# Attention with top-2 experts on one core: order of the low parts, the last block's routing between expert tiles, and the second table in four pieces

**Trace summary.** The page is one execution under the profiler, slowest core; times in us unless marked ns, Lnnn a source line. Parts: engine busy times, 40 slices in busy tenths (PEclk is TensorE's granted clock), DMA queues, the critical chain, the costliest instruction groups (busy, mean ns, idle before and its releaser), DMA issues.

```text
span 809.6 us, 18256 instructions
## 1 busy us (share of the span) xinstructions
PE 738.6 (91%) x5534; PEld 701.0 (87%) x5535; DVE 565.7 (70%) x1424; ACT 416.0 (51%) x837; POOL 311.4 (38%) x453
## 2 busy tenths in 40 slices
PE   6888898998999999999999996868799999999995
PEld 5888898998999999999999896758698999899994
DVE  3587787776768686867686987776566666666663
ACT  3456565655556565656565775644234333433342
POOL 6125565444235150504050402533544444444434
PEclk9999999999999999999999998899999999999998
DMA  6101121121111010100010434621455444444443
GB/s 210 39 27 54 53 87 53 47 67 40 40 40 34 22 52 17 39 28 27 4 51 1 142 105 172 228 98 20 101 100 106 72 72 78 80 73 72 77 74 39
DMA packets 46122, 55.53 MB, mean 69 GB/s; under 512 B 4832, under 2 KB 41440, under 8 KB 45792
## 3 DMA queue, kind: packets, MB, share of 16 engines
q1 hardware_dynamic: 31664, 35.17, 14.2%
q0 software_dynamic: 13568, 18.90, 12.8%
q10 hardware_dynamic: 816, 0.53, 0.2%
HBM read 30.43 MB, written 24.15 MB: 67 GB/s over the span
## 4 chain that ended last, share of the span: by engine, by line
PE 72%; DVE 15%; issue 4%; ACT 4%; POOL 2%; DMA 2%; DVEq 1%; POOLq 0%; ACTq 0%; SPq 0%
PE ps L468 43%; PE ps L566 7%; PE ps L570 7%; PE ps L568 7%; PE ps L690 4%; DVE ring_lo L931 3%; PE ps L534 2%; DVE x L1018 2%; DVE stat L1029 1%; DVE pair_max L975 1%; DVE ring L1001 1%; POOL xg_rows L1426 1%; DMA wg_sb<-in_L_ffn_Wg 1%; DVE w_lo L931 1%; ACT x_early L752 1%
## 5 line engine op out<-in xcount | busy, mean ns | idle before, releaser
L566 PE MATMUL ps<-v_hi,p_hi 128*128 128x266 f32 x528 | 159.8, 303 | 25.6 <-DVE ring_lo L931 24.8
L1458 POOL DMA_INDIRECT out<-y_sb,xf x71 | 110.3, 1554 | 128.9 <-ACT y_sb L899 65.1
L468 PE MATMUL ps<-q_hi,xt_hi 128*128 128x256 f32 (+1 forms) x544 | 154.8, 285 | 0.1
L570 PE MATMUL ps<-v_hi,ring_lo 128*128 128x266 f32 x528 | 153.5, 291 | 0.0
L468 PE MATMUL ps<-q_lo,xt_hi 128*128 128x256 f32 (+1 forms) x544 | 153.4, 282 | 0.0
L468 PE MATMUL ps<-q_hi,xt_lo 128*128 128x256 f32 (+1 forms) x544 | 153.2, 282 | 0.0
L568 PE MATMUL ps<-v_lo,p_hi 128*128 128x264 f32 x528 | 152.9, 290 | 0.0
L566 PEld LDWEIGHTS ps<-v_hi,p_hi 128*128 128x128 f32 x528 | 102.3, 194 | 32.1 <-issue 17.8
L774 ACT COPY ring<-ps 128x512 f32<-128x512 f32 (+1 forms) x136 | 78.0, 573 | 67.9 <-PE ps L468 67.9
L931 DVE TENSOR_TENSOR ring_lo<-ring,p_hi 128x512 fp32r<-128x512 f32 (+1 forms) x136 | 97.6, 717 | 19.9 <-ACT p_hi L790 19.9
L468 PEld LDWEIGHTS ps<-q_hi,xt_hi 128*128 128x128 f32 x544 | 103.4, 190 | 0.3 <-ACT ring L774 0.3
(11 more groups left out here) (212 smaller groups left out, 1701.0 us busy)
## 6 DMA issues: line engine op xcount, KB each, us to landing
xf<-xg_rows SPq DMA_DIRECT2D x71, 130.0 KB, 2.4
w_lo<-in_L_ffn_W SPq DMA_DIRECT2D x16, 512.0 KB, 3.9
x_res<-in_L_attn_in_features SPq DMA_DIRECT2D x16, 256.0 KB, 2.9
out<-x SPq DMA_DIRECT2D x16, 256.0 KB, 2.2
ring<-in_L_attn_in_features SPq DMA_DIRECT2D x8, 256.0 KB, 2.7
b_sb<-in_L_ffn_b SPq DMA_DIRECT2D x1, 2048.0 KB, 8.6
x_early<-in_L_attn_in_features SPq DMA_DIRECT2D x6, 256.0 KB, 6.4
out<-y_sb,xf POOLq DMA_INDIRECT x71, 3.8
```

The lines of the kernel that those rows point to most:

```text
L468: ins = nc.tensor.matmul(dst, a, b, start=start and k == 0, stop=stop and k == n - 1, skip_group_check=not check)
L566: nc.tensor.matmul(ps_o[:, j], hi, v_hi[:, kt], start=i == 0 and n == 0, stop=False, skip_group_check=True)
L570: ins = nc.tensor.matmul(ps_o[:, j], lo, v_hi[:, kt], start=False, stop=end, skip_group_check=True)
L1458: G.indirect_dma_start(out=out, out_offset=bass.IndirectOffsetOnAxis(ap=xf[:, u, C_TOK:C_TOK + 1].bitcast(U32), axis=0), in_=y_sb[:, u], i ...
```

**Timings so far.**

| | before |
|---|---|
| time, median of 3 runs (lowest to highest) | 811.13 us (810.78 to 811.7) |
| profiled execution: time, span | 811.36 us, 809.6 us |
| busy share: TensorE, VectorE, ScalarE, GpSimd | 91%, 70%, 51%, 38% |
| granted TensorE clock, mean of the span | 0.978 |
| granted clock 480-500, 500-520, 520-530 us | 0.94, 0.84, 0.76 |
| TensorE busy in 480-500, 500-520, 520-530 us | 12.22, 16.89, 8.42 us |
| TensorE waiting for ring_lo in 30-300, 300-480 us | 9.1, 3.9 us |
| ring_lo on VectorE, mean of 136 | 717 ns |
| one expert tile between 650 and 750 us (114 matmuls of 4 per tile) | 3.5 us |

**Computes.**

```python
def reference(x, Wq, Wk, Wv, Wo, Wg, W1, b1, W2, b2):      # x (1, 4096, 256)
    n = layernorm(x)
    Q, K, V = n @ Wq.T, n @ Wk.T, n @ Wv.T
    scores = where(causal, einsum('bqd,bkd->bqk', Q, K) / sqrt(256), -inf)
    x = x + (softmax(scores) @ V) @ Wo.T
    n = layernorm(x)
    probs = softmax(n @ Wg)                                # 8 experts
    top_vals, top_idx = top_k(probs, 2)
    top_vals = top_vals / sum(top_vals)
    # scores[e] of a token: its top_val where e is one of its two experts, else 0
    y[e] = relu((n * mask[e]) @ W1[e] + b1[e]) @ W2[e] + b2[e]
    return x + sum_e(y[e] * scores[e])
```

**Change tried.** In an attention step VectorE makes the low part ahead of the shift. The low parts of W2 of experts 0 to 3 are made on VectorE one step behind their high parts, those of 4 and 5 in the first expert tile, 6 in the second and 7 in the third; none is left on GpSimd. GpSimd adds the rows of tiles 0 and 1, then makes the last block's masks, adds 2 and 3, then its layer norm scale, and prepares and scatters its rows after the add of tile 8; ScalarE's and VectorE's parts move from tiles 5 to 6 to tiles 7 and 8. The second table is made in four tiles (9 to 12) instead of two (8 and 9), spread by TensorE at tile 14 and copied at 15.

```diff
--- before.py
+++ after.py
@@ -106,9 +106,10 @@
 B2_STEP = PV_STEP[first(NP2 - 1) + 5] + 1
 W2_STEP = [PV_STEP[first(NP2 - 1) + min(2 * e + 3, NP2 - 1)] + 4 for e in range(E)]
 ROWS_STEP = STEPS - 4
-EARLY_W2, POOL_W2 = 4, 5
-CHOOSE_TURN, STATS_TURN, RANK_TURN, NORM_TURN, SLOTS_TURN, SCATTER_TURN = 3, 4, 5, 6, 6, 5
-TAB_TURN, TAB_PS_TURN, TAB_COPY_TURN = 8, 10, 11
+EARLY_W2 = 4
+
+CHOOSE_TURN, MASK_TURN, STATS_TURN, SCALE_TURN, RANK_TURN, NORM_TURN, SLOTS_TURN, SCATTER_TURN = 3, 2, 4, 4, 6, 7, 8, 9
+TAB_TURN, TAB_PS_TURN, TAB_COPY_TURN = 9, 14, 15
 
 
 def moe_block(nc, x, wq, wk, wv, wo, wg, w1, b1, w2, b2, out):
@@ -1111,23 +1112,27 @@
                 V.tensor_copy(tab_words[:, r0:r1], ps_word[:, 0:r1 - r0])
                 V.tensor_copy(tile_e[:, t0:t1], ps_tab[:, 0, 0:t1 - t0]).then_inc(tab_ready, 1)
 
-            def second_table_tiles():
+            def second_tiles():
+                tiles_of(1, (P - 1.0) / P)
+
+            def second_ends():
 
                 link(V.tensor_tensor(cnt[:, 0], full[:, 0], full[:, 1], ALU.subtract))
                 link(V.tensor_scalar(cnt[:, 1], cnt[:, 0], float(NA), 0.0, ALU.add, ALU.max))
                 link(V.tensor_tensor(done[:, 0:E], cnt[:, 1], full[:, 0], ALU.min))
-                tiles_of(1, (P - 1.0) / P)
                 link(V.tensor_tensor(cnt[:, 3], cnt[:, 2], done[:, 0:E], ALU.subtract))
                 link(V.tensor_tensor_scan(full[:, 1], ones_e[:], cnt[:, 3], 0.0, ALU.mult, ALU.add))
 
-            def second_table():
+            def second_experts():
                 link(V.tensor_tensor(cnt[:, 0], done[:, 1:E + 1], done[:, 0:E], ALU.subtract))
                 link(V.tensor_tensor(cnt[:, 1], cnt[:, 0], cnt[:, 3], ALU.subtract))
                 link(V.tensor_scalar(cnt[:, 2], cnt[:, 1], float(P), float(REGION), ALU.mult, ALU.add))
                 link(V.tensor_scalar(past[:, 0], full[:, 1], iota_p[:, 0:1], None, ALU.is_le))
                 link(V.tensor_reduce(tab_c[:, 3:4], past[:, 0], AX.X, ALU.add))
                 V.tensor_scalar(tab_c[:, 0:1], tab_c[:, 3:4], E - 1.0, None, ALU.min)
-                V.tensor_scalar(tab_cb[:], tab_c[:, 3:4], E - 1.0, None, ALU.min)
+                link(V.tensor_scalar(tab_cb[:], tab_c[:, 3:4], E - 1.0, None, ALU.min))
+
+            def second_rows():
                 link(V.tensor_tensor(past[:, 1], past[:, 0], cnt[:, 2], ALU.mult))
                 link(V.tensor_reduce(tab_c[:, 3:4], past[:, 1], AX.X, ALU.add))
                 link(V.scalar_tensor_tensor(tab_c[:, 2:3], done[:, 0:1], float(P), tab_c[:, 3:4], ALU.mult, ALU.add))
@@ -1202,12 +1207,12 @@
                 for b in range(NP2):
                     if s == last(b) + 1:
                         max_of_queries(b)
+                u = unit_ahead(s, LOW_AHEAD)
+                if u is not None:
+                    p_low(u)
                 u = unit_ahead(s, SUB_AHEAD)
                 if u is not None:
                     shift(u)
-                u = unit_ahead(s, LOW_AHEAD)
-                if u is not None:
-                    p_low(u)
                 if s < NU:
                     running_max(s)
                 for p in at_step(T_STEP, s):
@@ -1215,6 +1220,8 @@
                         x_statistics(p + 2)
                 for e in at_step(W1_STEP, s - W1_WAIT):
                     w1_low(e)
+                for e in at_step(W2_STEP[:EARLY_W2], s - 1):
+                    w2_low(e)
                 if s == ROWS_STEP:
                     fx_low(0, 0)
                 if s == ROWS_STEP + 2:
@@ -1261,8 +1268,9 @@
                 gate_second(t, u)
                 if not (isinstance(t, int) and t in (0, FT - 1)):
                     fx_low(t + 1, (u + 1) % FU)
-                if isinstance(t, int) and t < E - POOL_W2:
-                    w2_low(POOL_W2 + t)
+                if isinstance(t, int) and t < 3:
+                    for e in (range(EARLY_W2, E - 2) if t == 0 else [E - 3 + t]):
+                        w2_low(e)
                 if isinstance(t, int) and t == CHOOSE_TURN:
                     choose(NP2 - 1)
                 if isinstance(t, int) and t == STATS_TURN:
@@ -1270,9 +1278,13 @@
                 if isinstance(t, int) and t == SLOTS_TURN:
                     slots(NP2 - 1)
                 if isinstance(t, int) and t == TAB_TURN:
-                    second_table_tiles()
+                    second_tiles()
                 if isinstance(t, int) and t == TAB_TURN + 1:
-                    second_table()
+                    second_ends()
+                if isinstance(t, int) and t == TAB_TURN + 2:
+                    second_experts()
+                if isinstance(t, int) and t == TAB_TURN + 3:
+                    second_rows()
                 if isinstance(t, int) and t == TAB_COPY_TURN:
                     copy_tables(1)
                 if not (isinstance(t, int) and t < 2):
@@ -1438,15 +1450,6 @@
                     if p + 2 < NP2:
                         x_scale(p + 2)
 
-            def w2_low(e):
-                pool.wait_ge(w2_hi_done, e + 1)
-                G.tensor_tensor(w2_lo[:, e, 0:HC * D], w2_lo[:, e, 0:HC * D].bitcast(F32),
-                                w2_hi[:, e, 0:HC * D].bitcast(F32), ALU.subtract).then_inc(w2_done, 1)
-
-            for e in range(POOL_W2):
-                w2_low(e)
-            masks(NP2 - 1)
-            x1_scale(NP2 - 1)
             pool.wait_ge(tab_ready, 1)
 
             def add_rows(t, u):
@@ -1458,12 +1461,16 @@
                 G.indirect_dma_start(out=out, out_offset=bass.IndirectOffsetOnAxis(ap=xf[:, u, C_TOK:C_TOK + 1].bitcast(U32), axis=0),
                                      in_=y_sb[:, u], in_offset=None, compute_op=ALU.add).then_inc(added[u], 16)
 
-            for u in range(FU):
-                if u == SCATTER_TURN:
+            for t in range(2 * FU):
+                if t == MASK_TURN:
+                    masks(NP2 - 1)
+                if t == SCALE_TURN:
+                    x1_scale(NP2 - 1)
+                if t == SCATTER_TURN:
                     prepare_rows(NP2 - 1)
                     scatter(NP2 - 1)
-                add_rows(u, u)
-            with pool.Fori(1, RA) as r:
+                add_rows(t, t % FU)
+            with pool.Fori(2, RA) as r:
                 for u in range(FU):
                     add_rows(r * FU + u, u)
             pool.wait_ge(tab_ready, 2)
```

**Effect.** Change in run time: -1.7%.

| | before | changed |
|---|---|---|
| time, median of 4 runs (lowest to highest) | 810.95 us (810.6 to 811.7) | 797.51 us (796.24 to 798.45) |
| ratio, 95% interval | | 0.9832 (0.9814 to 0.985) |
| profiled execution: time, span | 811.36, 809.6 us | 796.24, 794.5 us |
| the last block's output (start of `x` on VectorE) | 534.8 us | 528.3 us |
| first operation (`h_sb`) of tile 3 | 550.9 us | 543.3 us |

The change made the kernel 13.4 us faster. The profiled execution of the changed kernel is its fastest, 1.3 us under its median, so its trace shows 15.1 us of span. That falls into: 6.5 us up to the end of attention (0.2 of it before block 14's output at 492.7 us, 6.3 behind it), 1.1 by tile 3, 5.3 at the step from tile 7 to tile 8, 2.7 between tiles 8 and 16, and 0.5 given back behind it.

A forecast was written before the change was run, and what follows sets the result against it. TensorE was taken as the pacing engine, starving at three places. Terms 6 + 1 + 4 + 2.5 - 0.6 made about 13 us, taken as 11, giving 800 us, range 794 to 807.

The forecast's parts named there:

- Without GpSimd's subtractions VectorE gains 6.4 us and pays 4.9, and 6 us go at the end of attention: End of attention: four stretched low parts return to about 0.7 us, against four W2 subtractions of 1.22 us taken over.
- Of the 11.7 us that TensorE waits there, 6 go: End of attention: TensorE's value products wait 11.7 us for VectorE's low parts, of which 6 us were expected to go.
- The adds start near 550 instead of 560 us, worth 3.5 to 5 us: Tile 7 to tile 8: earlier adds bring tile 8's rows in time; 8.7 us against about 3.5, 4 us in the sum.
- Four pieces of the table give 2.5 us back: Expert tiles carrying the second table: the chain in four pieces was estimated to give back 2.5 us.
- One more subtraction in the first tile costs 0.6 us; the late scatter delays adds by 7 us, within their lead: Expert tiles: one more W2 low part costs 0.6 us; the scatter after the ninth add delays later adds 7 us, just affordable.
- Low part ahead of the shift gives 1 us: Earlier attention blocks: the order should give 1 us more over 13 us of waits, and might cost as much.
- I take 11 of the 13 us, for what new waits and a lower clock eat: Whole kernel: gains summed to about 13 us, cut to 11 us for new waits and a lower granted clock.

**Why the prediction was right, and where steps of it were off.**

The forecast was 800 us with a range of 794 to 807; the changed kernel takes 797.51 us against 810.95 us, ratio 0.9832 (0.9814 to 0.985). The main causes are two of nearly equal size. The low parts of the weight W2 left GpSimd, which ended a lock-out of VectorE on the path at the end of attention: with five of them put back alone the kernel took 803.5 us, 6.0 us more. And the first tiles' adds stand ahead of the last block's masks and norm scale, which lets the rows of tile 8 arrive in time: with that order put back alone it took 803.91 us, 6.4 us more. The second table in four pieces is worth 2.6 us by the same test. The order of low part and shift is worth 1.8 us by the medians, but the intervals overlap, and the trace shows it as a gain and a loss. The later scatter and the later spread of the table were not put back by themselves.

- **Without GpSimd's subtractions VectorE gains 6.4 us and pays 4.9, and 6 us go at the end of attention.** The prediction took VectorE's low parts of the probabilities, which took 1.6 to 2.9 us instead of 0.7 beside GpSimd's subtractions, against four subtractions of W2 that VectorE takes over. The size was right: from the output of block 14 to that of the last block it took 41.9 us before, 35.6 in the changed kernel, 40.7 with five of W2's low parts back on GpSimd. That VectorE's busy time stayed the same and the time fell all the same is because the stretched subtractions were the very ones that TensorE waited for (5.3 us between 512 and 535 us before, 2.1 after), while the added ones stand where they hold up little. The SBUF — State Buffer page of the Trainium skill (section "SBUF: two separate sides") calls the pair of ports that VectorE and GpSimd share an exclusive lock, so that the later one is fully blocked. The trace agrees: with W2's low parts back on GpSimd, two low parts that began 0.5 and 1.0 us behind a GpSimd subtraction both ended 0.54 us after it, and GpSimd's subtractions took 2.37 to 2.39 us with or without such a clash.
- **Of the 11.7 us that TensorE waits there, 6 go.** This step was off: the waits for the low part between 480 and 535 us fell only to 7.9 us, by 3.8. The rest goes with the granted clock: 0.80 between 515 and 520 us and 0.52 between 520 and 525 us before, 1.00 in both after. At 0.52 the 4.75 busy us between 520 and 525 us do the work of about 2.5 at full clock, an estimate from the rows below, so some 2.3 us were lost there. A stretch in which TensorE was busy 2.1 of 5 us stood ahead of the 0.52, and it is now busy 4.3 of 5 us. The prediction counted the clock only as something that eats gains. Windows of the kernel before, then of the changed one (stretch, length, busy us and number on TensorE, its weight loads, VectorE, ScalarE and GpSimd, granted clock, DMA share, GB/s):

```profile
515.00:520.00 5.00, 2.12 (x12) 1.81 (x12) 5.00 (x3) 2.94 (x5) 3.81 (x2) 0.80 0.94 332
520.00:525.00 5.00, 4.75 (x22) 4.76 (x23) 2.99 (x6) 1.87 (x4) 0.00 (x0) 0.52 0.12 15
```

```profile
515.00:520.00 5.00, 4.26 (x33) 3.83 (x31) 5.00 (x7) 4.11 (x7) 0.00 (x0) 1.00 0.96 328
520.00:525.00 5.00, 3.93 (x30) 3.72 (x31) 4.06 (x7) 4.46 (x8) 0.00 (x0) 1.00 0.57 189
```

- **The adds start near 550 instead of 560 us, worth 3.5 to 5 us.** Mechanism right, term too small: the first add is at 543.5 instead of 559.7 us (6.5 us of that is the earlier end of attention) and the step from tile 7 to 8 went from 8.7 to 3.4 us, 5.3 less; with masks and scale back ahead of the adds it is 9.7 us and the kernel 6.4 us slower. The wait for rows is 3.5 us in both; the rest, 1.8 us before and 2.8 in that run, comes behind it: there the clock is 0.50, and in that run TensorE does 16 matmuls in 3 us instead of 24. The sum took 4 us, too close to the bare wait.
- **Four pieces of the table give 2.5 us back.** Right: made in two pieces the table costs 2.6 us. A piece of 1.0 to 1.7 us beside the tile's own work on VectorE lengthens a tile of 3.5 us by 0.1 to 0.6 us, two pieces together by 1.5 to 2.2 us.
- **One more subtraction in the first tile costs 0.6 us; the late scatter delays adds by 7 us, within their lead.** The first cost 0.2 us (tile 0 to tile 2 took 6.9 us before, 7.0 after). The add behind the scatter came 8.3 us after the one ahead of it, and TensorE waits nowhere for rows from there on.
- **Low part ahead of the shift gives 1 us.** The net is small as forecast, but the size of its parts was not seen. From block 8's output to block 13's it gives 2.4 to 2.5 us, in each of four kernels that have it (196.6 us against 199.0 and 199.1). Near 90 us it costs 2.2 to 2.6 us in the same four: there TensorE's idle time gathers more in one place (it is busy 2.6 to 3.1 of the 6 us from 90 to 96 us in three of them, and 2.5 of the 4 us from 88 to 92 in the changed kernel; with the shift first 4.6 of 6 and 3.0 of 4), and the clock falls to its lower level, 1.2 GHz, for some 3 to 7 us. That the gathering brings the clock down is read from these windows and not shown by a run of its own.
- **I take 11 of the 13 us, for what new waits and a lower clock eat.** The allowance was not needed: 13.4 us came. That the sum came out so near is partly luck, since it had too little for the rows of tile 8 and nothing for the step from tile 2 to tile 3, which gave 1.3 us in the profiled runs (7.8 us before, 6.5 after) behind a wait of 2.8 us in both.

The four parts put back one at a time cost 16.7 us together, more than the 13.4 us of all. Part of that may be chance of the clock. The step from tile 2 to tile 3, where TensorE waits 2.8 us for the last part of W2 in all of them, took 6.5 us in the profiles of the changed kernel and of the one with two table pieces, where the clock stays at 1.00 behind the wait. It took 8.0 to 9.3 us in the other three, where the clock falls to between 0.50 and 0.56, though the code of these tiles is the same in two of those. So 2.8 us of what W2's low parts cost in the profile of that run stand at this step and not at the end of attention, which became 5.1 us longer. How much of the 3.3 us this explains is not settled. Nor can two profiles be compared by the time at one point alone: the first block's output starts at 50.7 us in the changed kernel and at 53.8 us with masks and scale first, with the same code up to there, and by block 14's the two are 0.1 us apart.

**To carry to other kernels.**

A two-input subtraction on GpSimd is not free while VectorE has two-input work on the critical path: look for VectorE instructions of one shape whose durations jump, and see whether they end a fixed time behind a GpSimd instruction. Where buffers are freed by an engine's in-order queue, put what frees them ahead of what nobody needs yet, and cut long chains of small operations to the slack that a tile leaves. Price a TensorE wait of some 3 us at more than its length, since the clock behind it may be at half: here a wait of 3.5 us lengthened its step by 5.3 and 6.3 us, and behind one of 2.8 us the step took 6.5 us at full clock and 8.1 us at half.

**What the runs showed of the hardware that was not expected.**

Idle time of the same sum can cost more when it stands together. Windows of the changed kernel, then of the one with the shift put back ahead of the low part:

```profile
84.00:104.00 20.00, 16.98 (x119) 16.18 (x118) 12.72 (x40) 10.02 (x23) 10.13 (x23) 0.83 0.19 60
```

```profile
84.00:104.00 20.00, 17.14 (x140) 16.43 (x139) 15.13 (x46) 11.50 (x25) 11.70 (x24) 1.00 0.21 67
```

TensorE is busy about 17 of 20 us in both, but the first has a clock of 0.50 between 92 and 96 us and the second 1.00 throughout: the records hold 119 matmuls in the first and 140 in the second.

The same wait does not always bring the clock down. Windows of the changed kernel, then of the one with GpSimd's masks and norm scale ahead of the first add, whose code for TensorE, VectorE and ScalarE is the same (GpSimd does nothing in either stretch):

```profile
537.00:540.00 3.00, 0.57 (x4) 0.57 (x5) 2.07 (x4) 1.03 (x2) 0.00 (x0) 1.00 0.00 0
540.00:543.00 3.00, 3.00 (x23) 2.69 (x21) 1.18 (x3) 0.99 (x2) 0.00 (x0) 1.00 0.02 5
```

```profile
537.00:540.00 3.00, 0.79 (x6) 0.80 (x7) 1.85 (x4) 0.81 (x1) 0.00 (x0) 1.00 0.00 0
540.00:543.00 3.00, 3.00 (x15) 2.81 (x15) 0.63 (x2) 0.84 (x2) 0.00 (x0) 0.56 0.02 5
```

TensorE was idle about 2.3 us in both; behind it one ran 23 matmuls in 3 us and the other 15. That is 1.6 us on one tile (8.1 against 6.5 us); the runs of the changed kernel differ by 2.2 us. The page TensorE: Matmul & The Clock Gate of the Trainium skill (section "What's actually happening") says that the clock is gated by how busy the array has recently been, and calls the place of the change run-variable; the two rows fit that.
